# Three engines' orders changed in a pipelined cross-attention and fp4 feed-forward kernel

### What does this kernel compute?

```python
# x (32,128,128), ctx (32,128,256), seq_len (32,1); 16 heads of 8; I = 352
def reference(x, ctx, seq_len, b, w_gate, w_up, w_down):
    q = layernorm(x) / sqrt(8)                    # first norm
    k, v = split(ctx, 2, axis=2)
    logits = q_heads @ k_heads^T + b + MASK * (1 - valid(seq_len))
    x = x + softmax(logits) @ v_heads             # residual
    n2 = layernorm(x)                             # second norm
    gate = fp4_linear(n2, w_gate)                 # fp4_linear: both operands to the fp4 grid,
    y = fp4_linear(n2, w_up)                      #   in blocks of 16 with scale = max|x| / 6
    h = silu(gate) * y
    return x + fp4_linear(h, w_down)              # last residual
```

### What does the change do?

In each step:

- TensorE: the second group of products, and the transposes of `o_cols`, are issued ahead of the `gq` transposes, not behind them. One of the `keep_warm(8)` calls of the last steps goes.
- ScalarE: the first half's exponential is ahead of the `gq_t` copy; the tanh is ahead of the `k_rows` copy.
- VectorE: the first norm's statistics and aggregation (tile t + 4) and the last residual (tile t - 6) come after the low part of the maxima (`NM_L`) and not around the block maxima of the fp4 grid; the second norm's statistics come ahead of `G_SHIFTED`, its aggregation still behind it.

```diff
@@ scalar, step(t)
+                n = t
+                if here(n):
+                    wait(act, st_done[0], n + 1)
+                    wait(act, pv_done, n - 1)
+                    nc.scalar.activation(probs[:, n % 2, 0], st_ps[:, :, :, :].rearrange("p e i q -> p (e i) q"), ACT.Exp).then_inc(exp_done[0], 1)
                 if t == 2:
...
                     copy(gq_t[:, :, :].rearrange("p c s -> p (c s)"), gq_ps).then_inc(gq_kept, 1)
-                n = t
-                if here(n):
-                    wait(act, st_done[0], n + 1)
-                    wait(act, pv_done, n - 1)
-                    nc.scalar.activation(probs[:, n % 2, 0], st_ps[:, :, :, :].rearrange("p e i q -> p (e i) q"), ACT.Exp).then_inc(exp_done[0], 1)
...
+                n = t - 3
+                if here(n):
+                    wait(act, gate_done, n + 1)
+                    wait(act, ffn_vec[F_GATE], n)
+                    nc.scalar.activation(th[:, :], gate_ps[:, 0:I], ACT.Tanh, scale=0.5).then_inc(tanh_done, 1)
                 n = t + 2
...
                     copy(k_rows[:, n % 3], rows_ps[:, :, :]).then_inc(k_kept, 1)
-                n = t - 3
-                # the same tanh
@@ vector, step(t)
                     nc.vector.scalar_tensor_tensor(g_in[:, U:G], gated[:, :], 0.5, up_ps[:, 0:I], ALU.mult, ALU.mult).then_inc(ffn_vec[F_H], 1)
-                # bn_stats into ln1_stats, n = t + 4
-                # tensor_tensor x_all += down_ps, n = t - 6
...
                     grid(n, G_AMAX)
-                # bn_aggr of ln1_stats, n = t + 4
...
                     nc.vector.tensor_tensor(part(n % 3, 1), nm, part(n % 3, 0).bitcast(F32), ALU.subtract).then_inc(max_vec[NM_L], 1)
...
+                    nc.vector.bn_stats(ln1_stats[:, :], x_all[:, n, :]).then_inc(ln1_vec[LN_STATS], 1)
...
+                    nc.vector.tensor_tensor(x_all[:, n, :], down_ps, x_all[:, n, :], ALU.add).then_inc(out_vec, 1)
...
+                    nc.vector.bn_aggr(ln_mv[:, LN1, :], ln1_stats[:, :]).then_inc(ln1_vec[LN_AGGR], 1)
-                n = t - 2
-                if in_grid(n):
-                    grid(n, G_SHIFTED)
                 n = t - 1
                 if here(n):
                     wait(dve, res_vec[O_RES], n + 1)
                     wait(dve, res_vec[LN2_AGGR], n)
                     nc.vector.bn_stats(ln2_stats[:, :], x_all[:, n, :]).then_inc(res_vec[LN2_STATS], 1)
+                n = t - 2
+                if in_grid(n):
+                    grid(n, G_SHIFTED)
@@ tensor, step(t)
                     weigh(n % 2)
                 if t >= B + 1:
                     keep_warm(8)
+                # second group: scores_and_turned(n, m, 1), then the transposes of o_cols, with their waits
                 if t == 2:
...
                         last = nc.tensor.transpose(gq_ps[:, c * P:(c + 1) * P], gq[:, c * P:(c + 1) * P], ident_f[:, :])
                     last.then_inc(gq_turned, 1)
-                if t >= B + 1:
-                    keep_warm(8)
-                # second group and transposes of o_cols
                 if t >= B + 1:
                     keep_warm(8)
```

More of the change, by code:

```diff
@@ L586, in step @@
                     nc.vector.scalar_tensor_tensor(g_in[:, U:G], gated[:, :], 0.5, up_ps[:, 0:I], ALU.mult, ALU.mult).then_inc(ffn_vec[F_H], 1)
[L587 to L599, removed]
                 if t == -2:
@@ L611, in step @@
                     grid(n, G_AMAX)
[L612 to L621, removed]
                 n = t - 2
@@ L660, in step @@
                     w_step(G_SCALED)
-                n = t - 2
-                if in_grid(n):
-                    grid(n, G_SHIFTED)
+                n = t + 4
+                if here(n):
+                    if n in FIRST_OF:
+                        dve.wait_ge(x_loaded[FIRST_OF[n]], 16)
+                    wait(dve, ln1_vec[LN_AGGR], n)
+                    nc.vector.bn_stats(ln1_stats[:, :], x_all[:, n, :]).then_inc(ln1_vec[LN_STATS], 1)
+                n = t - 6
+                if here(n):
+                    wait(dve, down_done, n + 1)
+                    wait(dve, up_done, upto(n + H_LAG + 1))
+                    nc.vector.tensor_tensor(x_all[:, n, :], down_ps, x_all[:, n, :], ALU.add).then_inc(out_vec, 1)
+                n = t + 4
+                if here(n):
+                    if n == 0:
+                        dve.wait_ge(pool_const, CONSTANTS)
+                    wait(dve, ln1_vec[LN_STATS], n + 1)
+                    wait(dve, shift_pool, n)
+                    nc.vector.bn_aggr(ln_mv[:, LN1, :], ln1_stats[:, :]).then_inc(ln1_vec[LN_AGGR], 1)
+                if t == -4:
+                    masks()
                 n = t - 1
@@ L777, in step @@
                     keep_warm(8)
+                n, m = t + 1, t
+                if here(n):
+                    wait(pe, max_vec[MAX0], n + 1)
+                if here(m):
+                    wait(pe, qm_kept, m + 1)
+                    wait(pe, exp_done[1], m)
+                scores_and_turned(n, m, 1)
+                if -1 <= t < 2:
+                    keep_busy(10)
+                n = t - 1
+                if here(n):
+                    wait(pe, o_kept, n + 1)
+                    for c in range(CH):
+                        last = nc.tensor.transpose(o_ps[:, 1, c * P:(c + 1) * P], o_cols[:, c * P:(c + 1) * P], ident_f[:, :])
+                    last.then_inc(o_turned, 1)
                 if t == 2:
```

### What did one profiled run look like?

The page is one execution under the profiler, slowest core; times in us unless marked ns, Lnnn a source line. Parts: engine busy times, 40 slices in busy tenths (PEclk is TensorE's granted clock), DMA queues, the critical chain, the costliest instruction groups (busy, mean ns, idle before and its releaser), DMA issues.

```text
span 295.5 us, 9425 instructions
## 1 busy us (share of the span) xinstructions
PE 252.0 (85%) x3331; PEld 192.4 (65%) x3331; DVE 245.5 (83%) x610; ACT 228.4 (77%) x490; POOL 183.5 (62%) x368
## 2 busy tenths in 40 slices
PE   0699787889999999999999998999999999975897
PEld 0697665556666666666666666666666666754786
DVE  5364857899999999999999999999999999866651
ACT  2316686999999999999999998999999998863320
POOL 5633545577676666666666666766666675566431
PEclk9999995999999999999999999999999999999999
DMA  4994000000000000000000000000000000000000
GB/s 134 320 333 144 3 3 2 0 2 0 3 21 3 18 2 21 3 18 2 21 3 19 2 21 2 20 0 22 3 18 2 20 4 18 2 20 1 21 18 20
DMA packets 11582, 9.55 MB, mean 32 GB/s; under 512 B 720, under 2 KB 10768, under 8 KB 11536
## 3 DMA queue, kind: packets, MB, share of 16 engines
q1 hardware_dynamic: 11536, 8.95, 10.2%
HBM read 6.85 MB, written 2.10 MB: 30 GB/s over the span
## 4 chain that ended last, share of the span: by engine, by line
POOL 28%; issue 27%; PE 23%; ACT 11%; DVE 8%; DMA 1%; POOLq 1%; SPq 0%; DVEq 0%; ACTq 0%
POOL gq L319 10%; PE s_ps L707 7%; POOL ln_pow L362 7%; PE gate_ps L796 7%; ACT g_abs L460 5%; POOL ln_var L358 5%; ACT q_rows L381 3%; PE up_ps L731 3%; DVE ln_stats L669 2%; POOL ln_slope L370 2%; PE rows_ps L697 2%; DVE ln_mv L675 2%; POOL g_scaled L334 1%; PE s_ps L736 1%; DMA bias_col<-in_L_xattn_b_dram 1%
## 5 line engine op out<-in xcount | busy, mean ns | idle before, releaser
L707 PEld LDWEIGHTS s_ps<-k_rows,q_rows 26*128 26x128 f32 x512 | 34.7, 191 | 27.1 <-ACT k_rows L381 19.6
L697 PE MATMUL rows_ps<-ident_f,q_split 128*128 128x128 f32 x256 | 41.5, 286 | 8.5 <-POOL q_split L327 8.5
L707 PE MATMUL s_ps<-k_rows,q_rows 26*128 26x128 f32 x512 | 43.8, 290 | 5.3 <-DVE neg_max L578 1.5
L334 POOL TENSOR_TENSOR g_scaled<-g_in,g_inv 128x480 f32<-128x480 f32 x34 | 34.1, 1004 | 18.7 <-DVE g_inv L543 18.5
L634 DVE TENSOR_REDUCE neg_max<-s_ps 128x8 f32<-128x1024 f32 x32 | 39.2, 1225 | 7.6 <-PE s_ps L707 7.6
L578 DVE TENSOR_REDUCE neg_max<-s_ps 128x8 f32<-128x1024 f32 x32 | 39.0, 1219 | 6.7 <-PE s_ps L707 6.7
L711 PE MATMUL st_ps<-qm_rows,k_rows 28*128 28x128 f32 x512 | 42.9, 285 | 0.0
L319 POOL TENSOR_TENSOR gq<-g_grid,g_scale 128x480 f32<-128x480 bf16 x34 | 34.1, 1003 | 6.3 <-DVE g_grid L551 6.3
L358 POOL TENSOR_TENSOR ln_var<-ln_mv,eps 128x2 f32<-128x2 f32 x37 | 15.5, 418 | 36.0 <-DVE ln_mv L675 34.0
L723 PE MATMUL o_ps<-probs,v_pad 128*32 128x128 f32 x1024 | 35.4, 280 | 2.1 <-ACT probs L393 2.0
L697 PEld LDWEIGHTS rows_ps<-ident_f,q_split 128*128 128x128 f32 x256 | 29.1, 144 | 10.6 <-issue 8.5
(11 more groups left out here) (95 smaller groups left out, 630.4 us busy)
## 6 DMA issues: line engine op xcount, KB each, us to landing
kv_all<-in_ctx_dram SPq DMA_DIRECT2D x1, 3072.0 KB, 20.3
out_dram<-x_all SPq DMA_DIRECT2D x16, 128.0 KB, 1.8
kv_all<-in_ctx_dram SPq DMA_DIRECT2D x1, 768.0 KB, 7.1
x_all<-in_x_dram SPq DMA_DIRECT2D x1, 384.0 KB, 4.9
kv_all<-in_ctx_dram SPq DMA_DIRECT2D x1, 256.0 KB, 3.5
w_raw<-in_L_ffn_w_down_dram SPq DMA_DIRECT2D x1, 176.0 KB, 4.1
x_all<-in_x_dram SPq DMA_DIRECT2D x1, 128.0 KB, 2.1
w_raw<-in_L_ffn_w_gate_dram SPq DMA_DIRECT2D x1, 128.0 KB, 3.3
```

Source lines behind the costliest of these rows:

```text
L334: nc.gpsimd.tensor_tensor(blocks(g_scaled[:, :]), blocks(g_in[:, :]), each_block(g_inv[:, :]), ALU.mult).then_inc(grid_vec[G_SCALED], 1)
L697: last = nc.tensor.transpose(rows_ps[:, i, :], src[:, 4 * i:4 * i + 4].rearrange("p h s d -> p (h s d)").bitcast(F32), ident_f[:, :])
L707: last_s = nc.tensor.matmul(s_ps[:, e, i, :], q_rows[at, n % 2, i, :], k_rows[at, n % 3, i, :], start=True, stop=True)
```

### How long did it take before?

| | before |
|---|---|
| median of 3 runs, us | 299.6 (298.08 to 299.66) |
| the profiled execution, its own time and its span, us | 297.29 and 295.5 |
| busy, of the span: PE, DVE, ACT, POOL | 85%, 83%, 77%, 62% |
| mean granted TensorE clock | 0.988 of full speed |
| one step: from one `gq` on POOL in the chain (154.97) to the next (162.45), us | 7.48 |

### What happened to the run time?

Run time went down by 2.8%.

The changed kernel takes 290.27 us, the median of 4 runs, against 299.02 us before in the same comparison: 0.9718 of the time (95% interval 0.9696 to 0.9741), 2.8% faster. The profiled execution took 290.24 us and its span is 288.4 us.

What follows compares the result with a forecast made beforehand. It took the round trip through gq and its transposes as the limit, then the second norm's: 2.7, about 1.2 and 3.3 us, 7.32 taken, 0.16 less over about 28 steps, 4.5 us; 295.2 us, range 292.0 to 299.5.

Steps and rivals of the forecast that it cites:

- gq and its transposes close the step, and the second group hangs on them: GpSimd to TensorE: gq 1.01 us and transposes 0.66, together 1.67 us, precede the second product group; the change removes them.
- VectorE's own work of 7.21 us a step stays, so the gain is capped at 0.27 us a step: VectorE, steady part: 7.21 us of a 7.48 us step is its own work, so at most 0.27 us goes.
- The norm's round trip sets the new step: Second norm, aggregation to next aggregation: three pieces sum to 7.2 to 7.4 us; 7.32 a step taken, 0.16 less.
- The middle term: VectorE, block maxima's start to second maxima: 1.39 us, perhaps 1.2 without the operation in between.
- The last term: VectorE, second maxima to next aggregation: 3.06 us before, about 3.3 with three moved operations and without the wait.
- The wait of g_shifted for g_abs goes: VectorE: its 0.20 us wait for g_abs should go, filled by three small operations and the second norm's statistics.
- About 28 steps, filling and draining unchanged: Whole pipeline: about 28 steady steps give 4.5 us; filling and draining stay.
- The three moved operations may delay the norm's chain, and then the kernel ends slower: VectorE, ahead of second norm's aggregation: full 0.6 us delay, 0.1 us more a step, about 302.5 us; slower chance 0.09.

### Why was the prediction right about the direction and wrong about the size?

The prediction was 295.2 us, with a range of 292.0 to 299.5; the changed kernel takes 290.27 us against 299.02 us before.

**What made the kernel faster.** Two limits of nearly the same length lay side by side, and the change takes away both. The first is the chain over GpSimd's gq. From the second norm's aggregation it goes over gq, its transposes and the second product group to the second maxima, 4.42 us, and from the product also over ScalarE's exponential, q_rows and g_abs to g_shifted, which waits 0.20 us for it. Lines of the chain of waits of the kernel before (start, length in us, what):

```profile
163.51 0.66 PE gate_ps L796 x4
164.17 0.25 PE s_ps L707
...
165.77 0.23 ACT q_rows L381
...
166.24 0.61 ACT g_abs L460
...
167.55 0.29 DVE ln_stats L669
```

The second limit is VectorE's own order. From the aggregation to the second maxima the timeline shows no idle time on VectorE. Before the change it fills the same 4.42 us; without the gq chain it still takes 4.39. Worked out from starts in the timelines, in us:

| kernel | aggregation to gq + gq to second maxima | in VectorE's order: to block maxima + to second maxima | second maxima to next aggregation | step |
|---|---|---|---|---|
| before | 2.06 + 2.36 = 4.42 | 3.03 + 1.39 = 4.42 | 3.06 | 7.48 |
| VectorE's order alone | 2.13 + 2.36 = 4.49 | shorter, then idle 0.37 | 3.05 | 7.53 |
| TensorE's and ScalarE's orders | not in the chain | 3.03 + 1.36 = 4.39 | 3.18 | 7.57 |
| the same, GpSimd's operation on q_split left out | not in the chain | 3.03 + 1.15 = 4.18 | 3.17 | 7.35 |
| TensorE's and ScalarE's orders, three operations moved on VectorE | not in the chain | 2.84 + 1.16 = 4.00 | 3.16 | 7.16 |
| the whole change | not in the chain | 2.87 + 1.16 = 4.03 | 3.14 | 7.17 |

With TensorE's and ScalarE's orders alone the kernel took 297.61 us (0.997 of before), with VectorE's alone 300.74 (1.010), with all three 290.27 (0.972). With VectorE's order alone the gq chain stays: VectorE is ready early and idles 0.37 us for the product. With TensorE's and ScalarE's orders alone the 0.20 us wait for g_abs goes, but g_shifted now starts 0.05 us ahead of GpSimd's addition x_all, which then takes 0.93 us and not 0.45, and the second norm's statistics wait 0.35 us for it.

VectorE's share is worth 0.40 us a step once the gq chain is out (7.57 to 7.17). Of these, 0.22 us is the wait inside g_scale beside GpSimd's q_split operation, 0.40 us against 0.18: with that operation left out (the low part of the queries is then zero) and VectorE's order unchanged the kernel took 294.04 us, 0.983 of before. With the three operations moved, leaving it out gained nothing measurable (289.18 us against 289.07). The other 0.2 us comes with the new place of three operations (the first norm's statistics and aggregation, and the last residual), which took up 0.51 us of VectorE's time ahead of the second maxima. That stretch gets 0.18 us shorter without them (4.18 to 4.00). Behind the second maxima they cost next to nothing (3.16 us with them against 3.17): there VectorE had idled 0.35 us for x_all, and x_all, no longer beside g_shifted, takes 0.46 us again. How much of that is the filled idle time and how much the shorter x_all, no run shows.

**Step by step.**

- *gq and its transposes close the step, and the second group hangs on them.* Right, but it was half. VectorE's order to the second maxima was as long within 0.03 us; the prediction called the norm's round trip the next limit and took it as mostly shorter already.
- *VectorE's own work of 7.21 us a step stays, so the gain is capped at 0.27 us a step.* This step failed, and it is why the range ended at 292.0 us, 28 steps of 0.27 us below 299.6 us. The 7.21 was busy time, and busy time holds waits inside an instruction. VectorE has the same instructions after the change and is busy 7.01 us a step (14.67 / 15 x 7.17). g_scale alone fell from 0.39 to 0.18 us and g_shifted from 0.75 to 0.64. The step lost 0.31 us, more than the cap. The Trainium skill, on the page Perfetto Trace Analysis, section Identifying the Most-Contended Engine, takes the vector engine's occupancy as a fair measure of how close it is to its roofline. This case's trace bounds that: at 96% busy, the step still got 4% shorter with no work taken away.
- *The norm's round trip sets the new step: 2.7 us at least from the aggregation to the block maxima, 1.39 or perhaps 1.2 to the second maxima, about 3.3 to the next aggregation; 7.2 to 7.4 together, and 7.32 was taken.* The terms came out at 2.87, 1.16 and 3.14, together 7.17, so the expected gain a step was half of the measured one (0.16 us against 0.31). The middle term was right at its lower end, but not for the reason given, the aggregation gone from between: with GpSimd's operation on q_split left out it was 1.15 us, though the first norm's aggregation still stood there. It was a wait for GpSimd. The last term was 0.16 too long: it counted the three moved operations and took the rest as unchanged, but the distance from g_shifted's start to the next operation alone fell from 0.67 to 0.56 us, as x_all no longer runs beside it.
- *The wait of g_shifted for g_abs goes.* Right: no wait after, 0.20 before. But taking it away is not enough: with TensorE's and ScalarE's orders alone it was gone as well, the wait for x_all stood in its place, and the kernel took 297.61 us.
- *About 28 steps, filling and draining unchanged.* The steps are about right: 26 of them gave 7.38 us. The ends were not unchanged but nearly cancel: the drain between gq starts gave 0.97, the fill took back 0.67 and the very end 0.58.
- *The three moved operations may delay the norm's chain, and then the kernel ends slower.* They did not: that piece takes 3.14 us with them.

Two waits inside instructions, g_scale behind q_split and x_all beside g_shifted, have one form: a VectorE and a GpSimd operation overlap, and one of them lasts longer. The Trainium skill, page SBUF — State Buffer, section Who interferes with whom, states that the two engines share one pair of SBUF ports, locked for a whole instruction, and that a VectorE tensor_scalar can contend for it in a two-port mode, and an operation with two SBUF inputs against a GpSimd operation that reads SBUF. The traces fit it in size: in the kernel before, g_scale ends 0.03 us after q_split does (164.48 and 164.45). That the port is the cause was not measured apart from the overlap.

### What carries over to other kernels?

When a change removes one chain, add up the second chain to the same instruction just as exactly, from starts: here 4.42 and 4.39 us stood side by side, and either part of the change alone was worth nothing or less. And when a wait goes, look at what the freed instruction will now run beside: here it met GpSimd's addition. Don't take an engine's busy share for a floor: compare an instruction's duration with its shortest one elsewhere in the trace, and look at what GpSimd runs at that moment. Where one engine's order changes, the engine that drains its results must follow, or it loses more (310.09 us with TensorE's order alone) than there was to gain.

### What did the runs show that was not expected?

- A 128x30 VectorE operation (g_scale) took 0.40 us when a GpSimd operation had started 0.1 us ahead of it, 0.18 when it came 0.1 us first.
- GpSimd's 128x128 addition took 0.93 us, and not 0.46, when VectorE's g_shifted had started 0.05 us ahead of it; and 0.98 when g_shifted started 0.02 us after it. With x_all 0.22 us ahead, as before the change, x_all kept its 0.45 and g_shifted took 0.75, not 0.64. Starts this close don't tell which of the two is delayed: in one step of the kernel before, g_shifted started 0.01 us after x_all, x_all kept 0.46 and g_shifted took 0.96, and that step took 7.69 us and not 7.48.
- The stretched x_all did not hide g_scale's wait. The two lie one behind the other: with x_all at 0.92 to 0.93 in nearly all steady steps, taking the other wait away still shortened the step by 0.22 us. What the stretch costs alone stays open: with a small copy put ahead of g_shifted on VectorE, which was meant to remove it, x_all still took 0.98 us (298.88 us, 1.002 of before).
